# Filler matmuls around the first chunk, and another bank for the last chunk's layer 1, in a DLRM tower

**Trace summary.** The page is one execution under the profiler, slowest core; times in us unless marked ns, Lnnn a source line. Parts: engine busy times, 40 slices in busy tenths (PEclk is TensorE's granted clock), DMA queues, the critical chain, the costliest instruction groups (busy, mean ns, idle before and its releaser), DMA issues.

```text
span 1162.5 us, 10957 instructions
## 1 busy us (share of the span) xinstructions
PE 1116.8 (96%) x3608; PEld 652.8 (56%) x3608; DVE 1083.0 (93%) x604; ACT 458.8 (39%) x383; POOL 520.5 (45%) x270
## 2 busy tenths in 40 slices
PE   0699999999999999999999999999999999999998
PEld 0355555556555555556555565555555555555554
DVE  1599999999999999999999999999999999999963
ACT  0134444333444433344444334444333444443424
POOL 6702445654445555454456544455555544450000
PEclk9899999999999999999999999999999999999999
DMA  7654543466554435555543455454445545433200
GB/s 222 200 165 129 148 136 118 108 153 162 161 139 137 126 108 143 161 161 139 132 135 106 140 161 161 139 146 128 112 129 160 161 140 160 131 123 96 55 1 0
DMA packets 63413, 154.94 MB, mean 133 GB/s; under 512 B 12753, under 2 KB 29394, under 8 KB 63394
## 3 DMA queue, kind: packets, MB, share of 16 engines
q1 hardware_dynamic: 52562, 146.98, 42.5%
q0 software_dynamic: 8192, 4.21, 3.0%
q10 hardware_dynamic: 2640, 3.50, 1.0%
HBM read 95.79 MB, written 8.39 MB: 90 GB/s over the span
## 4 chain that ended last, share of the span: by engine, by line
PE 93%; issue 2%; DVE 2%; ACTq 1%; another core or an unknown queue 1%; ACT 1%; DMA 0%; SPq 0%; DVEq 0%
PE z_ps L543 89%; PE u_ps L543 2%; PE mlp_ps L543 1%; DVE raw L450 1%; DVE prod_lo L457 1%; DVE prod L411 1%; DMA h_roll<-h_roll 0%; SPq L328 0%; ACT prod_hi L760 0%; SPq L329 0%; ACT h_roll L729 0%; ACT direct L747 0%; ACTq L713 0%; ACTq L715 0%
## 5 line engine op out<-in xcount | busy, mean ns | idle before, releaser
L543 PE MATMUL z_ps<-prod,w_sb 128*128 128x512 f32 x1536 | 692.8, 597 | 39.2 <-issue 28.4
L303 POOL DMA_INDIRECT gathered<-in_table,rows_sb x256 | 504.9, 1972 | 499.5 <-DVE h2x L464 428.8
L543 PEld LDWEIGHTS z_ps<-prod,w_sb 128*128 128x128 f32 x1536 | 292.7, 191 | 350.6 <-issue 333.8
L760 ACT CAST prod_hi<-raw 128x2048 fp32r<-128x2048 f32 x128 | 243.9, 1905 | 396.5 <-DVE raw L450 389.4
L450 DVE TENSOR_TENSOR raw<-h_roll,x_roll 128x2048 f32<-128x2048 f32 x128 | 293.1, 2290 | 5.6 <-DMA h_roll<-h_roll 2.1
L457 DVE TENSOR_TENSOR prod_lo<-raw,prod_hi 128x2048 fp32r<-128x2048 f32 x128 | 292.0, 2281 | 2.6 <-ACT prod_hi L760 2.6
L411 DVE TENSOR_TENSOR prod<-h_roll,x_roll 128x2048 f32<-128x2048 f32 x128 | 292.6, 2286 | 0.0
L543 PE MATMUL z_ps<-prod_hi,w_hi 128*128 128x512 f32 x520 | 215.4, 494 | 0.4 <-DVE prod_lo L457 0.4
L543 PE MATMUL z_ps<-prod_lo,w_hi 128*128 128x512 f32 x520 | 164.1, 395 | 0.0
L543 PE MATMUL z_ps<-prod_hi,w_lo 128*128 128x512 f32 x520 | 163.8, 395 | 0.0
L411 DVE TENSOR_TENSOR prod<-x_base,x_roll 128x2048 f32<-128x2048 f32 x63 | 143.4, 2286 | 12.8 <-DMA x_roll<-x_dram 10.8
(11 more groups left out here) (56 smaller groups left out, 240.8 us busy)
## 6 DMA issues: line engine op xcount, KB each, us to landing
x_roll<-x_dram SPq DMA_DIRECT2D x128, 512.0 KB
x_base<-x_dram SPq DMA_DIRECT2D x32, 512.0 KB
h_roll<-h_roll SPq DMA_DIRECT2D x32, 448.0 KB, 4.6
h_roll<-h_roll SPq DMA_DIRECT2D x32, 384.0 KB, 5.4
h_roll<-h_roll SPq DMA_DIRECT2D x32, 320.0 KB
x_dram<-gathered SPq DMA_DIRECT2D x64, 128.0 KB
h_roll<-h_roll SPq DMA_DIRECT2D x32, 192.0 KB
gathered<-in_table,rows_sb POOLq DMA_INDIRECT x256
```

The costliest lines, as they stand in the source:

```text
L303: nc.gpsimd.indirect_dma_start(gathered[:, u, g * DIM:(g + 1) * DIM], None, table, bass.IndirectOffsetOnAxis(ap=rows_sb[:, col:col + 1], a ...
L543: return nc.tensor.matmul(*args, **kw)
L760: nc.scalar.copy(prod_hi[:, b % SPLIT_RING, :, :], raw[:, :, :]).then_inc(hi_ready, 1)
```

**Old kernel.**

| what | value |
|---|---|
| time, median of 3 runs | 1158.95 us (1157.48 to 1160.01) |
| the profiled execution's span | 1162.5 us |
| TensorE busy (PE) | 1116.8 us, 96% |
| VectorE busy (DVE) | 1083.0 us, 93% |
| ScalarE busy (ACT) | 458.8 us, 39% |
| share of PE on the chain that ended last | 93% |
| mean granted clock, 20 to 40 us / 40 to 45 / 45 to 50 | 1.00 / 0.76 / 0.50 |
| PE busy in the same stretches | 10.13 of 20 us / 0 of 5 / 2.59 of 5 |

**Task.**

```python
e = stack([tbl_f[ids[:, f]] for f in range(32)], axis=1)          # 1024 x 32 fields x 32
h = e
for i, (W, b) in enumerate([(W0, b0), (W1, b1), (W2, b2)]):       # 128, 128, 1 outputs
    z = einsum('bhd,bmd,ohm->bod', h, e, W.reshape(O, H, 32))
    z = relu(z + b[None, :, None])
    h, direct = (z[:, :64], z[:, 64:]) if i < 2 else (None, z)
    directs.append(direct)
z = sum(concatenate(directs, axis=1), axis=-1)                    # 1024 x 129
h = concatenate([z, dense_ctx], axis=1)                           # 1024 x 145
h = maximum(h @ W_top1 + b_top1, 0)                               # 512
h = maximum(h @ W_top2 + b_top2, 0)                               # 256
y = h @ W_top3                                                    # 1
```

**Modification.** Filler matmuls (six behind the store of the first chunk's x, three behind the first chunk's layer 0) go into z1_ps, which is free there. Each is in float32 over 512 columns, and nothing reads what they write. The last chunk's layer 1 is accumulated in z0_ps. Its step waits for ScalarE's reads of layer 0 (h1_ready, direct0_ready) in place of those of layer 1, and layer 2's product of chunk 30 stands behind its first split pair. VectorE's sum over chunk 30's direct rows moves from inside the last step to behind it. The MLP takes its banks in the order z1, mlp, z0, and its first waits change with that.

```diff
--- before.py
+++ after.py
@@ -178,7 +178,11 @@
         z2_ps = psum("z2_ps", PART)
         mlp_ps = psum("mlp_ps", 2 * BANK)
 
-        mlp_banks = [t[:, k * BANK:(k + 1) * BANK] for t in (z0_ps, mlp_ps, z1_ps) for k in range(2)]
+        mlp_banks = [t[:, k * BANK:(k + 1) * BANK] for t in (z1_ps, mlp_ps, z0_ps) for k in range(2)]
+
+        def z1_of(c):
+
+            return z0_ps if is_last(c) else z1_ps
 
 
         ids_loaded = sem("ids_loaded")
@@ -496,7 +500,7 @@
                     whole(first1(c) + b, slot1(c) + b, h_roll[:, s, 0:PAIR, :], twice(x_roll[:, s, b, :]))
                     if split_last:
                         split_product(c, u, b)
-                    if b == 1 and not_first(c):
+                    if b == 1 and not_first(c) and not is_last(c):
                         sum_direct(c - 1, (u - 1) % UNROLL, group if u else group - 1)
                     if b == 2 and not_first(c):
                         layer2(c - 1, (u - 1) % UNROLL, group if u else group - 1)
@@ -516,6 +520,7 @@
             dve.wait_ge(w1_hi_ready, 1)
             nc.vector.tensor_tensor(w1_lo[:, :, :], w1_raw, w1_hi[:, :, :], ALU.subtract).then_inc(w1_ready, 1)
             over_chunks(dve, step)
+            sum_direct(CHUNKS - 2, UNROLL - 2, CHUNKS // UNROLL - 1)
             layer2(CHUNKS - 1, UNROLL - 1, CHUNKS // UNROLL - 1)
             sum_direct(CHUNKS - 1, UNROLL - 1, CHUNKS // UNROLL - 1)
             sum_z2(CHUNKS // UNROLL - 1)
@@ -606,25 +611,39 @@
                 last.then_inc(z2_done, 1)
 
             def step(c, u, group):
-                if not is_last(c):
+                if is_last(c):
+                    pe.wait_ge(h1_ready, 2 * CHUNKS)
+                    pe.wait_ge(direct0_ready, CHUNKS)
+                else:
                     layer0(c + 1, (u + 1) % UNROLL)
                     layer0_pairs16(c + 1)
 
-                wait(pe, h2_ready, 2 * c)
-                wait(pe, direct1_ready, c)
-                if not_first(c):
-                    layer2_u(c - 1, (u - 1) % UNROLL)
+                    wait(pe, h2_ready, 2 * c)
+                    wait(pe, direct1_ready, c)
+                    if not_first(c):
+                        layer2_u(c - 1, (u - 1) % UNROLL)
                 for b in range(ROLLS):
-                    whole(z1_ps, first1(c) + b, slot1(c) + b, w1_sb[:, b * PAIR:(b + 1) * PAIR, :], start=b == 0)
-                    split(z1_ps, c, b, stop=b == ROLLS - 1)
+                    whole(z1_of(c), first1(c) + b, slot1(c) + b, w1_sb[:, b * PAIR:(b + 1) * PAIR, :], start=b == 0)
+                    split(z1_of(c), c, b, stop=b == ROLLS - 1)
+                    if b == 0 and is_last(c):
+                        layer2_u(c - 1, (u - 1) % UNROLL)
                     if b == 3 and u == 0 and not_first(c):
                         layer2_sum(c, group - 1)
 
 
+            def keep_clock(count):
+
+                for _ in range(count):
+                    mm(z1_ps[:, 0:BANK], w0_sb[:, 0, :], w0_sb[:, :, :].rearrange("p r n -> p (r n)"),
+                       start=True, stop=True)
+
             pe.wait_ge(w0_ready, 1)
+            pe.wait_ge(x_stored[0], 32)
+            keep_clock(6)
             layer0(0, 0)
             pe.wait_ge(w16_ready, 1)
             layer0_pairs16(0)
+            keep_clock(3)
             pe.wait_ge(w1_ready, 1)
             pe.wait_ge(ones_ready, 16)
             over_chunks(pe, step)
@@ -650,8 +669,8 @@
 
             pe.wait_ge(mlp_loaded, 16 * 7)
 
-            pe.wait_ge(direct0_ready, CHUNKS)
-            pe.wait_ge(h1_ready, 2 * CHUNKS)
+            pe.wait_ge(direct1_ready, CHUNKS - 1)
+            pe.wait_ge(h2_ready, 2 * (CHUNKS - 1))
             pe.wait_ge(direct_summed, CHUNKS // BATCH_HALVES)
             pe.wait_ge(z2_row[0], 16 * UNROLL)
             for n in range(M1):
@@ -741,10 +760,10 @@
                 wait(act, u_done, c - 1)
                 for half in range(2):
                     nc.scalar.activation(h2[half * HID:(half + 1) * HID, s, :],
-                                         z1_ps[0:HID, half * BANK:(half + 1) * BANK], ACT.Relu,
+                                         z1_of(c)[0:HID, half * BANK:(half + 1) * BANK], ACT.Relu,
                                          bias=b1_sb[0:HID, :]).then_inc(h2_ready, 1)
 
-                nc.scalar.activation(direct[HID:P, s, :], z1_ps[HID:P, :], ACT.Relu,
+                nc.scalar.activation(direct[HID:P, s, :], z1_of(c)[HID:P, :], ACT.Relu,
                                      bias=b1_sb[HID:P, :]).then_inc(direct1_ready, 1)
 
             def relu2(done, summed):
```

**Forecast.** TensorE was taken as the bound at the end, waiting for ScalarE to empty z1_ps; 2.66 us of idle plus 1.69 us of low clock made 4.35 us, so 1158.95 - 4.35 = 1154.6 us, likely between 1152.6 and 1156.8.

**Effect.** New time over old: 0.9963, so close to no change.

| | before | after |
|---|---|---|
| time, median | 1159.78 us (1157.48 to 1161.79, 6 runs) | 1155.58 us (1154.48 to 1157.34, 6 runs) |
| ratio to before | | 0.9963, 95% interval 0.9952 to 0.9974 |
| span of the profiled execution | 1162.5 us | 1153.9 us |
| TensorE busy | 1116.8 us | 1123.5 us |
| first matmul that counts (not filler) | 28.44 us | 26.85 us |

The change takes 4.2 us off the medians. Between the two the kernel after loses 0.7 us, in short pauses ahead of layer 2's products at 292.23 and 326.14 us, whose cause stays open. Which of the two halves is in every run, the experiments have to say.

A forecast was written before the change was run, and what follows sets the result against it.

The forecast's parts named there:

- The sum at the end: At chunk 31's first matmul on z1_ps: 2.66 us of idle and 1.69 us of low clock removed, in all 4.35 us.
- VectorE keeps up: In the last chunk: VectorE's second product ready by about 1105.2 us, wanted by TensorE at about 1107.3.
- Nothing at the start: At chunk 0: no gain expected, as TensorE's low-clock passes aren't on the path and the filler fits into idle time.
- a higher clock there: At the start, from the filler: it only makes TensorE wait longer for VectorE, with no gain expected.
- the opposite case: At the start: filler or a clock falling between delays ScalarE's first activation; 7.2 us on the path gives 1161.8; slower 0.04.

**Why the prediction was right, and where a step of it was off.**

The main cause is the wait at the last chunk. In the kernel before, TensorE stood 2.66 us idle until ScalarE had read chunk 30 out of the bank that chunk 31 needed, and the eight passes behind the wait then took 5.29 us instead of 3.60, as the clock had fallen (0.74 granted in that stretch). With the last chunk's layer 1 in the free bank and layer 2's product behind its first split pair, and with no filler, the kernel took 1156.3 us against 1160.55 us of before (29 runs; ratio 0.9966, interval 0.9953 to 0.9978). The whole change has 0.9963, and the filler alone 0.9997 (0.9988 to 1.0006).

- **The time.** 1154.6 us was forecast (1152.6 to 1156.8), 1155.58 us was measured. The forecast took 4.35 us from a median of 1158.95 us; the medians of the six runs each lie 4.2 us apart. The base itself came out 0.8 us higher with more runs, and that is most of the miss.
- **The sum at the end.** It was 2.66 us of idle and 1.69 us of low clock. In the traces the distance from chunk 30's last group of passes to chunk 31's second group of eight float32 passes fell from 12.15 to 7.56 us, by 4.59 us. The clock's part was read by itself: with three filler matmuls in the wait, and the wait left as it was, the distance fell by 1.68 us. This rests on the traces; the time of that kernel, at a ratio of 0.9992 (0.9983 to 1.0001), is too close to before to show it. With only the bank changed, and layer 2's product left ahead of chunk 31, the distance fell by 2.65 us and the ratio was 0.9977 (0.9968 to 0.9987): that is the clock's 1.68 us and 0.97 us of the idle, from 2.66 to 1.68. The last 1.94 us came with the product's new place.
- **VectorE keeps up.** It was expected to have its second product of the chunk ready about 2 us ahead of need. It was ready 2.00 us ahead, and no matmul of the last chunk after the change has idle time ahead of it.
- **What was undersized.** The missing 0.24 us of the sum is layer 2's product: in the chain it takes 1.10 us behind an idle TensorE and 0.86 us when it follows other matmuls. The sum counted only the gap and the eight passes. The timed runs can't tell 4.35 us from 4.59.
- **Nothing at the start: right in the time, wrong in the path.** It was said that TensorE's passes there aren't on the path, since the chain runs through ScalarE's first activation, held by an unnamed queue for 9.11 us. In all five later profiles, three of them with no filler at the start, that activation waited 4.0 to 5.7 us and was released by TensorE, so chunk 0's passes were on the chain. The 9.11 us belonged to the one profiled execution of before, which came to the chain's long TensorE part 3.7 to 4.7 us later than the others. Had the two profiles been compared without a run of each half, the filler would have been credited with 4.65 us.
- **And the filler did slow those passes.** It was also said that a higher clock there would only make TensorE wait longer for VectorE. It did wait longer: 2.2 us instead of 0.6 or less ahead of chunk 0's second eight passes. But behind that longer wait the clock fell, and the eight passes took 5.3 to 5.4 us instead of 3.7, so ScalarE's first activation began 6.39 us behind its product and not 4.69. A clock that falls between the filler and the work was what the prediction named for the opposite case; it happened, at 1.7 us and not at the 7.2 us that were priced for the filler's own passes (these took 6.80 and 2.74 us in the trace). It cost nothing that can be measured (0.9997) because the rolled rows landed at 50.65 us with the filler and at 50.53 us without. The prediction had no reason for that, so in this step its time came out right partly by luck. Why the landing stays put is open; in these five profiles the DMA share of 45 to 50 us, just before it, was 0.97 to 1.01.

The Trainium skill ("TensorE: Matmul & The Clock Gate", section "What's actually happening") says that the default state of TensorE's clock is the throttled one and that activity releases it. This case agrees: filler with no use to the result kept the granted clock at 1.00, which is 2.4 GHz, over the last wait, where idle time had ended in 1.2 GHz, and the same eight passes took 3.60 us instead of 5.29.

**What to carry to other kernels.**

An idle gap of TensorE can cost more than its length when low clock follows it: here 2.66 us of gap and 1.7 us of slower passes behind. Look first for a wait that has only a shared buffer behind it, in the one step where another buffer is free, and let the work that depends on the slow engine go behind work that is ready. Filler matmuls keep the clock at most. In the last wait three of them saved 1.68 us in the trace and nothing clear of the noise in the time; at the start they left a hole of 2.2 us ahead of the real work, and the clock fell for it. And before two profiles are compared, look for a wait that only one of them has.

**What the runs showed of the hardware that was not expected.**

- Idle of 1.68 us left the granted clock at 1.00 and the eight passes at 3.60 us; idle of 2.66 us did not, and neither did 2.21 us at the start (eight passes 5.29 us). In the other places of the six traces it was the same: behind 1.46 and 1.52 us the eight passes took 3.70 us, and behind 2.64 us at 57.26 us the granted clock of 55 to 60 us was 0.69.
- The clock doesn't fall at the same point behind the same idle: behind 2.66 us, layer 2's product took 1.10 us and the eight passes 5.29 us in one execution, 1.89 and 4.54 us in another; the distance over both was 12.15 us each time.
- At the start the granted clock read 1.00 up to 30 us in the kernel before and after, while the passes of before stood 0.86 us apart and those of after 0.43.
- A profiled execution can hold a wait that others don't have: 9.11 us of ScalarE on an unnamed queue in one of six. What that queue was stays open.
- The roll of h landed between 50.5 and 51.6 us in five profiles, although its first transfer was issued between 39.36 and 42.29 us.
